# First cross-attention with score tiles in pairs of 64 rows and a new order of work on TensorE, ScalarE, VectorE and GpSimd

### What is the reference?

```python
q = split_heads(queries @ Wq + bq)
k = split_heads(keys @ Wk + bk)
v = split_heads(values @ Wv + bv)
scores = jnp.einsum('bhqd,bhkd->bhqk', q, k) / jnp.sqrt(jnp.float32(HD))
scores = jnp.where(mask, jnp.float32(-1000000000000000.0), scores)
attn = jax.nn.softmax(scores, axis=-1)
ctx = jnp.einsum('bhqk,bhkd->bhqd', attn, v)
ctx = ctx.transpose(0, 2, 1, 3).reshape(b, sq, d)
return ctx @ Wo + bo
```

### What was edited?

Four things are rewritten in the stage. First, heads are handled in two halves of eight: in each half two tiles of four heads are made together, one from the upper 64 rows of queries and keys and one from the lower 64 rows, in two banks (four banks in all: two of them held the queries' projection and every second batch's values before). The key block is half as wide, since both tiles use the same columns. Second, the order of a slot changes on TensorE, ScalarE and VectorE: TensorE does the second half's scores of batch b first, then the output of b-2, the rest of b-1, and then the first half's scores of b+1; ScalarE has at most one 128-column copy between two groups of exponentials. Third, work moves from ScalarE to GpSimd: the placing of the values (four small copies), the spread of the inverses, and the high part of a piece of the next stage's weights (the low part was there already). ScalarE also no longer writes a second copy of the queries. Fourth, the first two batches' tokens are normalised, transposed and projected inside the end of the self-attention before. The weight Wq is scaled once by VectorE in place of a scale at each copy. The order of the four groups of heads, and of the output weights' rows with it, is permuted.

```diff
@@ -485,9 +485,13 @@
         context_values_tensor(pe, m, range(0, 4))
     transpose_probs(B - 1, 1)
     if layer == 0:
+        cross0_tokens_tensor(pe, m, 0, 0)
+        cross0_tokens_tensor(pe, m, 1, 1)
         context_values_tensor(pe, m, range(4, 6))
     values(B - 1, 1, 1)
     if layer == 0:
+        cross0_project_tensor(pe, m, 0, 0)
+        cross0_project_tensor(pe, m, 1, 1)
         context_values_tensor(pe, m, range(6, B // 2))
...
@@ -569,6 +573,14 @@
             context_keys_scalar(act, m, 3)
 
     for_batches(act, slots)
+    if layer == 0:
+        cross0_tokens_scalar(act, m, 0, 0)
+        cross0_tokens_scalar(act, m, 1, 1)
+        cross0_xT_scalar(act, m, 0, 0)
+        cross0_xT_scalar(act, m, 1, 1)
+        loaded(act, m, "x0")
+        cross0_q_scalar(act, m, 0, 0)
+        cross0_q_scalar(act, m, 1, 1)
...
@@ -678,6 +690,10 @@
     moments_vector(v, m, m.att_k[layer], 1)
     for_batches(v, slots)
     if layer == 0:
+        loaded(v, m, "x0")
+        v.tensor_scalar(m.w["x0Wq"][:, :], m.w["x0Wq"][:, :], XHD ** -0.5, None, ALU.mult).then_inc(m.bias_scaled, 1)
+        scale_bias(v, m, "x0bq", XHD)
...
@@ -734,118 +752,144 @@
 CR_SEMS = ["shift_ready", "xn_ready", "xT_in_psum", "xT_ready", "q_proj", "q_high", "q_ready", "kblk_ready", "vblk_ready",
            "scores_ready", "negmax_ready", "exp_done", "probsT_in_psum", "probsT_ready", "av_done",
...
 def cr_tiles(m):
     t = Namespace()
     ar = m.arena
-    t.Kblk = [(m.Kblk_parts[:, H * KL * p:H * KL * (p + 1)], m.Kblk_parts[:, H * KL * (2 + p):H * KL * (3 + p)])
+    t.P = [ar[:, 512 * g:512 * g + QK] for g in range(QUAD)]
+    t.PT = [ar[:, 2048 + 512 * g:2560 + 512 * g] for g in range(QUAD)]
+    t.Kblk = [(m.Kblk_parts[:, 4 * QK * p:4 * QK * p + 2 * QK], m.Kblk_parts[:, 4 * QK * p + 2 * QK:4 * QK * (p + 1)])
               for p in range(2)]
...
-    t.O = [m.OV, m.PJ[1]]
+    t.xT = [m.XTs[:, 0:T], m.XTs[:, T:2 * T]]
+    t.S = [m.S[0], m.S[1], m.PJ[0], m.PJ[1]]
     return t
+
...
+
+    return m.S[b] if isinstance(b, int) and b < 2 else m.MX
+
...
+def cross0_tokens_tensor(pe, m, b, p):
+    s, t = m.cr, cr_tiles(m)
+    pe.wait_ge(s["xn_ready"], b + 1)
+    if isinstance(b, int) and b < 2:
+        pe.wait_ge(m.att[0]["exp_done"], U * B)
+    else:
+        if isinstance(b, int) and b == 2:
+            pe.wait_ge(m.att[0]["res_done"], B)
+        else:
+            pe.wait_ge(s["invT_ready"], b - 2)
+    pe.transpose(first_bank(m, b)[:, 0:T], t.xn[p], m.ident).then_inc(s["xT_in_psum"], 1)
...
 def cross0_tensor(pe, m):
     s, t = m.cr, cr_tiles(m)
...
-    def scores(b, p, u):
-        n = U * b + u
-        if u == 0:
+    def scores(b, p, v):
+
+        if v == 0:
             pe.wait_ge(s["q_ready"], b + 1)
             pe.wait_ge(s["kblk_ready"], b + 1)
-        need(pe, s["exp_done"], n - 1)
-        mask = m.maskb[:, bass.ds(b * KL, KL)].unsqueeze(1).to_broadcast([128, HU, KL])
-        pe.matmul(m.S[u % 2][:, 0:HU * KL].rearrange("p (j k) -> p j k", j=HU), m.identb[:, :], mask,
-                  start=True, stop=False)
-        cols = slice(HU * KL * u, HU * KL * (u + 1))
-        split_product(pe, m.S[u % 2][:, 0:HU * KL], t.qT[p], (t.Kblk[p][0][:, cols], t.Kblk[p][1][:, cols]),
-                      start=False).then_inc(s["scores_ready"], 1)
...
+        need(pe, s["exp_done"], QUAD * b + 2 * v - 2)
+        mask = m.maskb[:, bass.ds(b * KL, KL)].unsqueeze(1).to_broadcast([128, QUAD, KL])
+        for g in (2 * v, 2 * v + 1):
+            pe.matmul(t.S[g][:, 0:QK].rearrange("p (j k) -> p j k", j=QUAD), m.identb[:, :], mask, start=True, stop=False)
+        for i, (query, key) in enumerate(((1, 0), (0, 1), (0, 0))):
+            for g in (2 * v, 2 * v + 1):
+                rows, cols = slice(64 * (g % 2), 64 * (g % 2) + 64), slice(QK * v, QK * (v + 1))
+                ins = pe.matmul(t.S[g][:, 0:QK], t.qT[p][query][rows, :], t.Kblk[p][key][rows, cols],
+                                start=False, stop=(i == 2))
+                if i == 2:
+                    ins.then_inc(s["scores_ready"], 1)
+
+    def transpose_probs(b, v):
+        for g in (2 * v, 2 * v + 1):
+            n = QUAD * b + g
+            pe.wait_ge(s["exp_done"], n + 1)
+            need(pe, s["probsT_ready"], n - 1)
+            for j in range(QUAD):
+                ins = pe.transpose(m.TP[g % 2][0:KL, j * 128:(j + 1) * 128], t.P[g][:, j * KL:(j + 1) * KL], m.ident)
+            ins.then_inc(s["probsT_in_psum"], 1)
+
+    def values(b, p, v):
+        pe.wait_ge(s["probsT_ready"], QUAD * b + 2 * v + 2)
+        if v == 0:
             pe.wait_ge(s["vblk_ready"], b + 1)
-            need(pe, s["oT_ready"], b - 1)
-        for j in range(HU):
-            ins = pe.matmul(t.O[p][32 * j:32 * j + 32, 0:T], t.Vblk[p][:, 32 * (HU * u + j):32 * (HU * u + j) + 32],
-                            t.PT[u % 2][0:KL, j * 128:(j + 1) * 128], start=(u == 0), stop=(u == U - 1))
+            need(pe, s["oT_ready"], b)
+        for g in (2 * v, 2 * v + 1):
+            for j in range(QUAD):
+                ins = pe.matmul(m.OV[32 * j:32 * j + 32, 0:T], t.Vblk[p][:, 32 * (QUAD * g + j):32 * (QUAD * g + j) + 32],
+                                t.PT[g][0:KL, j * 128:(j + 1) * 128], start=(g == 0), stop=(g == QUAD - 1))
         ins.then_inc(s["av_done"], 1)
...
     def transpose_inverse(b):
 
         pe.wait_ge(s["inv_ready"], b + 1)
-        need(pe, s["res_done"], b)
-        pe.transpose(m.MX[:, 0:T], t.spread, m.ident)\
-            .then_inc(s["invT_in_psum"], 1)
+        if known_first(b):
+            pe.wait_ge(s["q_ready"], 3)
+        else:
+            pe.wait_ge(s["res_done"], b)
+        pe.transpose(m.MX[:, 0:T], t.spread, m.ident).then_inc(s["invT_in_psum"], 1)
 
     def output(b):
         pe.wait_ge(s["oT_ready"], b + 1)
+        pe.wait_ge(s["q_ready"], min(b + 4, B) if isinstance(b, int) else b + 4)
+        need(pe, s["invT_ready"], b + 1)
         pe.matmul(m.MX[:, 0:D], m.ones[0:1, :], m.w["x0bo"][0:1, :], start=True, stop=False)
         pe.matmul(m.MX[:, 0:D], t.oT, m.w["x0Wo"][:, :], start=False, stop=True).then_inc(s["out_done"], 1)
 
-    loaded(pe, m, "x0")
     pe.wait_ge(m.mask_ready, 1)
     pe.wait_ge(m.const_ready, 2)
     pe.wait_ge(m.v01_taken, B // 2)
     pe.wait_ge(m.k0_taken, NG)
     pe.wait_ge(m.k1_taken, NG)
-    transpose_tokens(0, 0)
...
     def slots(b, p):
-        for u in range(U):
-            n = U * b + u
-            scores(b, p, u)
-            if not (known_first(b) and u < 2):
-                transpose_probs(n - 2, (u - 2) % U)
-            if not (known_first(b) and u < 3):
-                values(b if u == 3 else b - 1, p if u == 3 else 1 - p, (u - 3) % U)
-            if u == 0 and not known_last(b):
-                transpose_tokens(b + 1, 1 - p)
-            if u == 2 and not known_first(b):
-                transpose_inverse(b - 1)
-            if u == 1 and not known_last(b):
-                project(b + 1)
-            if u == 0 and not (isinstance(b, int) and b < 2):
-                output(b - 2)
-
+        scores(b, p, 1)
+        if not (isinstance(b, int) and b < 2):
+            output(b - 2)
+        if not known_first(b):
+            transpose_probs(b - 1, 1)
+            values(b - 1, 1 - p, 0)
+            transpose_inverse(b - 1)
+        if not known_last(b):
+            scores(b + 1, 1 - p, 0)
+        if not (isinstance(b, int) and b + 2 >= B):
+            cross0_tokens_tensor(pe, m, b + 2, p)
+        transpose_probs(b, 0)
+        if not (isinstance(b, int) and b + 2 >= B):
+            cross0_project_tensor(pe, m, b + 2, p)
+        if not known_first(b):
+            values(b - 1, 1 - p, 1)
+
+    scores(0, 0, 0)
     for_batches(pe, slots)
-    transpose_probs(U * B - 2, U - 2)
-    values(B - 1, 1, U - 3)
     output(B - 2)
-    transpose_probs(U * B - 1, U - 1)
-    values(B - 1, 1, U - 2)
+    transpose_probs(B - 1, 1)
+    values(B - 1, 1, 0)
...
     s, t = m.cr, cr_tiles(m)
...
-    def spread_inverse(b):
-        act.wait_ge(s["inv_done"], b + 1)
-        need(act, s["invT_in_psum"], b)
-        act.activation(t.spread.rearrange("p (j u d) -> p u j d", j=HU, u=U),
-                       t.inverse.rearrange("p (u j) -> p u j", u=U).unsqueeze(3).to_broadcast([128, U, HU, XHD]),
...
-    def place_values(b, p):
-        need(act, s["av_done"], U * (b - 1))
-        for u in range(U):
-            own = t.Vblk[p].rearrange("k (u j c) -> k u j c", u=U, j=HU)[:, u, :, XHD * u:XHD * (u + 1)]
-            heads = m.V01[0:KL, bass.ds(b * 2 * D + 32 * u, 32)].rearrange("k (j c) -> k j c", j=HU)
-            ins = act.activation(own, heads, ACT.Copy)
-        ins.then_inc(s["vblk_ready"], 1)
...
     def slots(b, p):
-        for u in range(U):
-            exps(b, p, u)
-            if u == 1 and not known_first(b):
-                spread_inverse(b - 1)
-            if u == 0 and not known_last(b):
-                take_xT(b + 1)
-            if u == 2 and not known_first(b):
```

(290 more changed lines are left out.)

23 lines of the change are left out of this document (6 added, 17 removed).

### Where does the old version spend its time?

One profiled execution on the slowest core, in us unless ns is written; L12 is line 12 of the kernel. 1 busy time (PEld: TensorE's weight loads), 2 busy tenths in 40 slices (PEclk: granted clock), 3 DMA queues, 4 the chain that ended last, 5 costly groups with the idle time before them and its releaser, 6 DMA issues.

```text
span 1046.2 us, 28059 instructions
## 1 busy us (share of the span) xinstructions
PE 981.6 (94%) x10050; PEld 839.6 (80%) x10050; DVE 612.9 (59%) x1636; ACT 571.7 (55%) x2294; POOL 323.1 (31%) x231
## 2 busy tenths in 40 slices
PE   4999999998799998899999998899999997968998
PEld 3888888885577776798999998788888886757997
DVE  4677777776677777655421222566666665774343
ACT  2656656652699996444444443656665554643442
POOL 1332233225688883200000000233322235113322
PEclk9999999999899998799999999999999998968999
DMA  5222222225200000000000000000000001000000
GB/s 223 81 63 80 80 80 80 66 75 190 81 1 0 0 0 2 1 1 1 1 1 1 1 1 1 2 1 0 0 0 0 0 1 69 1 1 1 10 10 21
DMA packets 40032, 32.18 MB, mean 31 GB/s; under 512 B 34450, under 2 KB 35748, under 8 KB 39332
## 3 DMA queue, kind: packets, MB, share of 16 engines
q1 hardware_dynamic: 39364, 27.49, 8.3%
q0 software_dynamic: 608, 3.88, 1.0%
HBM read 21.92 MB, written 9.44 MB: 30 GB/s over the span
## 4 chain that ended last, share of the span: by engine, by line
PE 89%; DVE 5%; ACT 3%; issue 2%; DMA 0%; POOL 0%; ACTq 0%; SPq 0%; DVEq 0%; POOLq 0%
PE PJ L1427 11%; PE S L396 7%; PE PJ L376 6%; PE TP L408 6%; PE PJ L382 6%; PE MX L439 5%; PE S L80 3%; PE S L82 3%; PE S L81 3%; PE OV L1662 3%; PE OV L430 3%; PE OV L427 3%; PE PJ L80 3%; PE TP L80 2%; PE TP L82 2%; PE TP L81 2%
## 5 line engine op out<-in xcount | busy, mean ns | idle before, releaser
L699 POOL TENSOR_TENSOR arena<-arena,small 128x512 f32<-128x512 f32 x128 | 133.1, 1040 | 305.8 <-DVE small L596 305.8
L504 ACT ACTIVATE arena<-S,small 128x128 f32<-128x128 f32 x512 | 180.9, 379 | 84.4 <-DVE small L590 84.4
L1427 PEld LDWEIGHTS PJ<-W,arena 128*128 128x128 f32 x1024 | 122.8, 192 | 4.8
L1427 PE MATMUL PJ<-W,arena 128*128 128x128 f32 x1024 | 123.1, 275 | 0.0
L590 DVE TENSOR_REDUCE small<-S 128x4 f32<-128x512 f32 x128 | 82.4, 686 | 59.0 <-PE S L396 59.0
L504 ACT ACTIVATION_READ_ACCUMULATOR arena<-S,small 128x1 f32 x512 | 111.9, 218 | 0.0
L232 POOL TENSOR_TENSOR rstd<-st,consts 128x12 f32<-128x12 f32 (+1 forms) x12 | 19.9, 1655 | 280.3 <-DVE st L224 280.3
L883 ACT ACTIVATE arena<-S,small 128x120 f32<-128x120 f32 x256 | 90.8, 399 | 15.1 <-DVE small L960 14.9
L1494 ACT ACTIVATE arena<-S,b1T 128x512 f32<-128x512 f32 x64 | 43.6, 689 | 92.9 <-PE S L82 92.6
L1525 DVE SCALAR_TENSOR_TENSOR X<-PJ,arena,X 128x128 f32 (+1 forms) x96 | 27.0, 345 | 111.1 <-PE PJ L1427 111.1
L526 ACT ACTIVATE arena<-PJ 128x512 f32<-128x512 f32 x64 | 38.3, 598 | 93.1 <-PE PJ L82 93.1
(11 more groups left out here) (280 smaller groups left out, 2205.9 us busy)
## 6 DMA issues: line engine op xcount, KB each, us to landing
v_scratch<-arena SPq DMA_DIRECT2D x16, 512.0 KB, 2.6
arena<-v_scratch SPq DMA_DIRECT2D x16, 512.0 KB, 4.2
W<-in_W SPq DMA_DIRECT2D x2, 2048.0 KB, 10.7
wqkv<-in_wqkv POOLq DMA_DIRECT2D x1, 1536.0 KB, 6.8
W<-in_w13T POOLq DMA_DIRECT2D x1, 1152.0 KB, 5.4
X<-in_x SPq DMA_DIRECT2D x1, 1024.0 KB, 4.8
out<-X SPq DMA_DIRECT2D x4, 256.0 KB, 2.3
ctxT<-in_ctxT SPq DMA_DIRECT2D x1, 960.0 KB, 10.1
```

Of the source, the lines that this page charges most:

```text
L504: ins = act.activation(t.P[u][:, j * 128:(j + 1) * 128], m.S[u % 2][:, j * 128:(j + 1) * 128], ACT.Exp, bias=t.negmax[u][:, j:j + 1], accu ...
L699: po.tensor_tensor(P, P, t.inverse[u].unsqueeze(2).to_broadcast([128, HU, 128]), ALU.mult)\
L1427: ins = pe.matmul(m.PJ[e % 2][:, i * D:(i + 1) * D], H[:, c * GT + i * T:c * GT + (i + 1) * T], m.w["W2"][:, (e * C0 + c) * D:(e * C0 + c ...
```

### How fast was the old version?

| what | before |
| --- | --- |
| median of three runs | 1050.93 us (1048.77 to 1052.59) |
| the profiled execution's own time | 1048.05 us |
| its span in the trace | 1046.2 us |
| TensorE busy in the span | 94% |
| VectorE, ScalarE, GpSimd busy | 59%, 55%, 31% |
| granted TensorE clock, mean | 0.972 |
| first and last exponential of the stage | 272.3 us, 407.1 us |
| in 350 to 360 us: TensorE, VectorE, ScalarE, GpSimd busy | 9.88, 7.71, 8.31, 8.85 us of 10 |

### Faster or slower?

Change in run time: -1.0%.

| what | before | changed |
| --- | --- | --- |
| median time | 1051.51 us (4 runs) | 1041.20 us (4 runs) |
| ratio, with 95% interval | 1 | 0.9899 (0.9870 to 0.9929) |
| the profiled execution's own time | 1048.05 us | 1041.98 us |
| its span in the trace | 1046.2 us | 1039.5 us |
| TensorE, VectorE, ScalarE, GpSimd busy, us | 981.6, 612.9, 571.7, 323.1 | 968.9, 604.1, 552.2, 290.9 |

The changed kernel is 1.0% faster, about 10 us; 1037 us was forecast. One execution of the changed kernel at 1059.02 us, at a lower granted clock (0.947 in place of 0.967 to 0.969), is left out of the ratio but counts in the median of its four; without it the median is 1040.41 us.

The account below looks back on a forecast made before the run. TensorE bounds the first cross-attention stage before the change; afterwards a loop through GpSimd sets 7.9 us a batch. Gains of 11 + 4.5 - 1, written as 14 us, give 1037 us, range 1027 to 1046.

Parts of the forecast that it names:

- The price of a pair of score tiles: First cross-attention stage, TensorE: two mask products and three double products cost about 1.08 us where it was 1.72.
- The circle through GpSimd: First cross-attention stage: the loop of GpSimd's and TensorE's parts gives 7.9 us a batch, 0.75 us less, 15 times, 11 us.
- GpSimd's part: In that loop: placing values (about 0.45 us), 3.5 us of key products, then the spread (0.25); 4.4 us with handoffs.
- TensorE's part: In that loop: from transposing the inverses until the next last values product, 3.5 us.
- The row from which the doubling was read: Self-attention profile: 1024 64-row score products keep TensorE busy 0.074 us each, one alone takes 0.287, so they overlap in pairs.
- TensorE alone: First cross-attention stage: score pairs take 1.28 us from a batch of 8.67 us, so TensorE alone could go at 7.4.
- The stage's start: First two queries made ahead: of the gap from 264.1 us to first scores at 269.77, about 4.5 us go.
- Draining: Stage's end: draining a pair in place of a unit costs about 1 us.
- The rival on the slow side: ScalarE waits for the late inverse between exp groups, loop stretches to 9.2 us a batch, kernel 1055 us; slower 0.05.

### Why was the prediction near, and which terms were off?

The forecast was 1037 us, 14 us less, with 1027 to 1046 as the range; the kernel took 1041.2 us, 10.3 less by the medians. The direction and the mechanism held: a circle of waits through GpSimd, and not TensorE's own work, sets the pace. The price of a pair of score tiles was too low and the filling of the pipeline was left out; the end of the stage went better than forecast and made up for a small part.

**The main cause of the outcome.** The stage's batches take 8.20 us in place of 8.65, and the stage starts 4.1 us earlier. TensorE needs much less time for a batch, but most of that does not count, because a circle of waits through GpSimd sets the pace: GpSimd places the values only after TensorE's last values product, then makes 3.5 us of key products, then spreads the inverses, and TensorE waits for that spread before the next scores. With the placing moved behind the spread on GpSimd, and nothing else changed, a batch took 7.28 us and the kernel 1028.4 us, 10.3 us less by the ratios. That is as much again as the whole change brought.

**The circle through GpSimd** was forecast at 7.9 us a batch and measured at 8.20. GpSimd's part was forecast at 4.4 us and is 4.38, but by luck in part: the placing was put at 0.45 us and takes 0.65, and the handoffs that were added for took next to nothing, as each operation starts when the one ahead ends. TensorE's part was forecast at 3.5 us and is 3.82.

**The step that was off is the price of a pair of score tiles.** It was put at 1.08 us, two mask products and three doubled products, as if products in 64 rows took half the time. It is 1.35 us. With the products over all 128 rows in place of 64 (the scores are then not the network's) the same pair took 1.73 us, and the kernel 4.9 us more by the ratios. So overlap saves 0.38 us there, not 0.64. The weight loads show where the rest lies: they stand idle 0.40 us ahead of this pair's 64-row products and 0.33 us behind them, and in full rows they do not. The 0.27 us that were left out of a pair are most of the 0.3 by which TensorE's part of the circle was short.

The row from which the doubling was read did not show it. It set 0.074 us, the share of busy time of a 64-row product in the self-attention, beside 0.287 us, the duration of one. But durations overlap for full-width products too: sixteen of the same 128 columns take 1.95 us together in the kernel before, 0.122 each. Share against share, the 64-row product takes six tenths of the time and not half.

**TensorE alone** was forecast to need 7.4 us a batch, and with the circle gone a batch took 7.28. That the two are close is luck. All 1.28 us were to come from the 64-row products; they bring 0.73 (with the circle gone, 8.01 us a batch in full rows against 7.28). The other 0.64 come with the rest of the change, to which the forecast gave no price. By the traces most of them are the larger groups: transposes in groups of eight and values products in groups of sixteen take TensorE 1.54 us for half a batch, in groups of four and eight 1.78. While the circle stands little of either counts: with full-width products a batch of the changed kernel took 8.51 us, 0.14 less than the old one, and the 64 rows brought 0.31 more.

**The stage's start** was forecast at 4.5 us. The first scores came 4.1 us earlier, and with most of the early start undone the kernel took 4.5 us more by the ratios, 3.0 by the stage's end in the trace. Filling the pipeline, from the first scores to the first output, had no term and took 1.5 us more than before. TensorE waits 2.87 us there for the first exponentials, and behind that works 4 us at a granted clock of 0.50; the kernel before had 4 us at 0.50 as well, but was partly idle in them. How the 1.5 us divide between the two was not measured.

**Draining** was forecast to cost 1 us. The last three batches took 2.1 us less than before.

**The sum.** The forecast's terms, 11 + 4.5 - 1, give 14.5 us, written as 14; the stage gained 10.2. The twelve steady batches were short by 3.5 us (5.5 in place of 9), the filling by 1.5 and the start by 0.4, and the end of the stage was better by about 0.9 (2.1 in place of three times 0.75 less 1). So the result stood nearer to the forecast than the terms did, by a small error on the other side.

**The rival on the slow side**, a circle stretched to 9.2 us by ScalarE's wait for the late inverse, was wrong by 1.0 us a batch. ScalarE does wait 1.6 us there in a batch (11.0 us in seven), but it has the time: it is busy 40.8 us of 50, and in the steady part TensorE never waits over 0.5 us for its exponentials.

**What is open.** The share of ScalarE's relief (value placing, spread, weights' high part and the second query copy, all taken from it) was not tried by itself, nor was the grouping of transposes and values products; the 0.64 us are the work of all that is new besides the 64 rows.

### What carries over to other kernels?

When work goes to an engine with idle time, write down what each of its operations waits for and who waits for it, and walk the whole circle back to where it began; the circle's length is a lower bound of the period, whatever the busy shares say. In an in-order list an operation that waits late and is needed late (placing the values, needed a slot later) goes behind those that someone waits for now. Half-height products win less than half: of a pair that should have gone from 1.72 us to 1.08 they took 1.35, so take their price from rows that compare busy shares with busy shares, and expect the change of height to cost something at both ends (longer runs of such products were not tried here). And put like products in a row together: in the traces, larger groups of transposes and values products took two times 0.24 us less of TensorE in a batch, where the 64 rows brought 0.73.

### What did the runs show of the hardware?

- Six 64-row products of 480 columns, in two row halves and two banks, keep TensorE busy 0.92 us where six full-width ones keep it busy 1.65. With the mask products ahead a pair takes 1.35 us against 1.73. Ahead of the 64-row products the weight loads stand idle 0.40 us and behind them 0.33, while the products keep the engine busy throughout; the weights of the first come 0.50 us after the mask product's start, in full rows 0.21.
- Four GpSimd copies of 120x32 take 0.65 us together, 209 ns each by the mean; a 384-column copy takes 502 ns. Twelve times fewer columns take only 2.4 times less (the larger copy also casts), so small copies had been forecast too low (0.45 us for the four).
- GpSimd's product of two 960-column inputs takes 1.79 us and one of 1920 columns 3.40. The Trainium skill, page "GPSIMD Engine Reference", section 3.1, gives about 2.6 cycles an element for two inputs, which at the 1.2 GHz of its own example would be an estimate of 2.08 us for 960 columns. The measurement, 1.79 us, is lower and decides.
- In the changed kernel, with TensorE busy 1.1 of 4 us (268 to 272 us), the granted clock was still 1.00 until 270 us and then 0.60 to 272 us; it stood at 0.50 from 272 to 276 us, while TensorE was busy all the time.
